# Two graph layers with row norms on one core: the place of three weight loads in ScalarE's program, and the order of TensorE's matmuls within a chunk

**Trace summary.** How to read it: one execution, slowest core, us unless ns; L and a number is a source line. 1 busy time by engine, 2 the same in 40 slices (tenths; PEclk the granted TensorE clock), 3 DMA queues, 4 the chain that set the end, 5 groups by cost and what they waited for, 6 DMA issues and landing times.

```text
span 398.5 us, 7167 instructions
## 1 busy us (share of the span) xinstructions
PE 372.3 (93%) x2840; PEld 280.1 (70%) x2840; DVE 236.2 (59%) x686; ACT 112.7 (28%) x165; POOL 0.9 (0%) x8
## 2 busy tenths in 40 slices
PE   0596899999999999999999999999999999999993
PEld 0485677767676676877754765455988888888883
DVE  4756336253431633336384547936359999999985
ACT  3663435427143162352501320014101000000010
POOL 0000000000000000000000000000000000000000
PEclk9999999999999999999999999999999999999998
DMA  7999999999899689795600000002030000000000
GB/s 295 423 419 417 421 420 419 422 396 365 340 339 389 266 323 416 285 371 214 246 22 5 2 0 2 0 2 85 22 107 28 2 28 26 29 2 26 29 34 22
DMA packets 13424, 76.28 MB, mean 191 GB/s; under 512 B 1488, under 2 KB 2512, under 8 KB 4944
## 3 DMA queue, kind: packets, MB, share of 16 engines
q1 hardware_dynamic: 11664, 73.41, 46.4%
q10 hardware_dynamic: 1728, 2.43, 1.7%
HBM read 71.63 MB, written 4.19 MB: 190 GB/s over the span
## 4 chain that ended last, share of the span: by engine, by line
PE 86%; DMA 8%; DVE 3%; ACT 1%; issue 1%; SPq 0%; ACTq 0%; DVEq 0%
PE ps L518 28%; PE ps L586 27%; PE ps L482 23%; PE ps L535 4%; DMA w1t_sb<-in_w_t 3%; DMA stage<-in_adj_t 3%; PE ps L502 2%; PE ps L509 2%; DMA rows<-in_x 2%; PE ps L493 1%; PE ps L608 1%; DVE a L703 1%; DVE xparts L711 1%; PE ps L466 0%; DVE gparts L753 0%
## 5 line engine op out<-in xcount | busy, mean ns | idle before, releaser
L482 PE MATMUL ps<-xparts,a 128*128 128x256 f16 x1024 | 121.3, 275 | 7.5 <-ACT a L339 5.2
L482 PEld LDWEIGHTS ps<-xparts,a 128*128 128x128 fp8e4 x1024 | 100.5, 99 | 29.4 <-ACT a L339 9.5
L518 PE MATMUL ps<-a,gparts 128*128 128x512 fp8e4 x512 | 116.4, 379 | 0.0
L586 PE MATMUL ps<-stage,a 128*128 128x256 f16 x992 | 109.1, 273 | 0.3 <-DVE rows L892 0.3
L586 PEld LDWEIGHTS ps<-stage,a 128*128 128x128 fp8e4 x992 | 97.0, 98 | 12.0 <-DVE rows L892 0.6
L518 PEld LDWEIGHTS ps<-a,gparts 128*128 128x128 f16 x512 | 50.0, 98 | 55.5 <-issue 2.9
L339 ACT ACTIVATE a<-stage 128x1024 fp8e4<-128x1024 int32 x42 | 43.4, 1050 | 18.9 <-DMA stage<-in_adj_t 18.9
L892 DVE SCALAR_TENSOR_TENSOR rows<-ps,inv,rows 128x128 f32<-128x128 f32 x124 | 43.1, 347 | 5.3 <-PE ps L586 5.2
L443 ACT ACTIVATE std<-mv,cols 128x1 f32<-128x1 f32 x32 | 9.4, 295 | 98.0 <-DVE mv L905 98.0
L703 DVE CAST a<-stage 128x1024 fp8e4<-128x1024 int32 x42 | 28.1, 686 | 11.0 <-DMA stage<-in_adj_t 10.8
L694 DVE TENSOR_TENSOR stage<-stage,a 128x2048 uint32<-128x2048 uint32 x14 | 32.1, 2290 | 0.2
(11 more groups left out here) (70 smaller groups left out, 207.7 us busy)
## 6 DMA issues: line engine op xcount, KB each, us to landing
stage<-in_adj_t SPq DMA_DIRECT2D x42, 1024.0 KB, 9.1
a<-in_adj_t SPq DMA_DIRECT2D x22, 1024.0 KB, 10.2
rows<-in_x SPq DMA_DIRECT2D x4, 512.0 KB, 5.7
x_dram<-rows ACTq DMA_DIRECT2D x8, 256.0 KB, 4.5
xparts<-x_dram SPq DMA_DIRECT2D x2, 1024.0 KB, 4.9
out<-rows SPq DMA_DIRECT2D x7, 256.0 KB, 2.0
out<-rows SPq DMA_DIRECT2D x4, 64.0 KB, 1.6
w1t_sb<-in_w_t ACTq DMA_DIRECT2D x1, 128.0 KB, 12.3
```

Of the source, the lines that this page charges most:

```text
L482: mm = pe.matmul(sums1(s)[:, t, :], a8[:, s, j, t * P:(t + 1) * P], xparts[:, j, :], start=(j == 0 and t % 2 == 0), stop=(j == TILES - 1), ...
L518: mm = pe.matmul(ps[:, acc_bank(g), :], gparts[:, j, part * D:(part + 1) * D], a8[:, g, j, :], start=(first and j == jg * GT and part == 0 ...
L586: mm = pe.matmul(ps[:, P3_BANKS[t % 4], part * 2 * D:(part + 1) * 2 * D], a8[:, t // GT, j, (t % GT) * P:(t % GT + 1) * P], g1parts[:, j, ...
```

**Starting point.**

| | before |
|---|---|
| TensorE matmul busy | 372.3 us, 93% of the span |
| VectorE busy | 236.2 us, 59% |
| ScalarE busy | 112.7 us, 28% |
| TensorE idle until its first matmul | 11.1 us |
| ScalarE cast of half a chunk (L339), mean | 1050 ns |
| VectorE cast of half a chunk (L703), mean | 686 ns |
| VectorE split of `g0` (L753), mean | 751 ns |
| share of the chain of waits on TensorE | 86% |
| share of the chain of waits on DMA | 8% |

**Reference program.**

```python
def layer(h, w_self, w_neigh):
    return relu(h @ w_self.T + (A @ h) @ w_neigh.T)

A = adj.astype(float32)
x = layernorm(x + (x + A @ x))                       # pass 1 over A
h = layer(x, L1_gnn_w_self_0, L1_gnn_w_neigh_0)      # pass 2 over A
x = layernorm(x + layer(h, L1_gnn_w_self_1, L1_gnn_w_neigh_1))   # pass 3 over A
```

**Modification.** ScalarE issues the three weight loads after its cast of chunk 4 of group 0, not after its cast of chunk 7. TensorE waits for VectorE's cast at the head of a chunk, multiplies VectorE's two tiles (8 matmuls), then waits for ScalarE's cast and multiplies ScalarE's two tiles. The flags that open and close the accumulation follow the new order.

```diff
@@ scalar program, group s, chunk c
                     if n >= EARLY:
                         cast(n)
-                    if n == CHUNKS - 1:
+                    if n == 4:
                         act.dma_start(wn0t_sb[:], wn0_t).then_inc(w_in, 16)
                         act.dma_start(ws0t_sb[:], ws0_t).then_inc(w_in, 16)
                         act.dma_start(w1t_sb[:], w1_t).then_inc(w_in, 16)
@@ pass1_chunk(s, c)
-                pe.wait_ge(cast_act, s * CHUNKS + c + 1)
-                pe.wait_ge(cast_dve, s * CHUNKS + c + 1)
                 if s == 0:
                     pe.wait_ge(x_lo, c + 1)
                 elif c == 0 and s > 1:
                     pe.wait_ge(pass1_read, 1 if s == 2 else s)
-                for j in range(c * GT, (c + 1) * GT):
+                by_act, by_dve = range(c * GT, c * GT + ACT_TILES), range(c * GT + ACT_TILES, (c + 1) * GT)
+                pe.wait_ge(cast_dve, s * CHUNKS + c + 1)
+                for j in (*by_dve, *by_act):
+                    if j == by_act[0]:
+                        pe.wait_ge(cast_act, s * CHUNKS + c + 1)
                     for t in range(GT):
 
                         mm = pe.matmul(sums1(s)[:, t, :], a8[:, s, j, t * P:(t + 1) * P], xparts[:, j, :],
-                                       start=(j == 0 and t % 2 == 0), stop=(j == TILES - 1), skip_group_check=True)
+                                       start=(j == by_dve[0] and c == 0 and t % 2 == 0),
+                                       stop=(j == by_act[-1] and c == CHUNKS - 1), skip_group_check=True)
                 if c == CHUNKS - 1:
                     mm.then_inc(pass1_done, 1)
```

**Forecast.** TensorE was taken as the bound from 45.77 us, with arriving chunks and small steps setting the pace before it. An entrance 0.87 us earlier, limited by chunk 12, gave 400.53 - 0.87 = 399.66; expected 399.7 us, range 399.1 to 400.5.

**Outcome.** The kernel needs nearly the same time, 0.27% less.

The changed kernel took 399.38 us (median of 9 runs, 399.06 to 400.33) against 400.53 us (median of 9 runs taken for this comparison, 400.30 to 400.81). The ratio over all these runs is 0.9973, with a 95% interval of 0.9964 to 0.9982 (the two medians alone give 0.9971): it is 0.27% faster. The profiled execution took 399.45 us with a span of 397.5 us, 1.0 us less than before. The changed lines push the later ones down by two or three: the matmul of pass 1 is now L484, the small product L505, VectorE's cast L706.

What follows compares the result with a forecast made beforehand.

Steps and rivals of the forecast that it cites:

- From 45.77 us TensorE is the bound, so a lead at the entrance reaches the end: Dense stretch: TensorE busy 53.60 of the next 54.23 us and all 130 us behind; an earlier start moves the end equally.
- The weights will be there, and the product moves by 1.06 us: First small product before the dense stretch: weights asked for some 7.5 us earlier; product, splits and cast move forward 1.06 us.
- the delay: Group 0: moved weight bytes push chunks 5 to 7 back about 1 us; spare time should absorb ScalarE's 1.4 us issuing.
- The next limit is chunk 12, landing at 44.08: Entrance to the dense stretch: chunk 12's estimated arrival lets TensorE begin at about 44.9 instead of 45.77, gaining 0.87 us.
- ScalarE's half is last, so multiplying VectorE's half first gives 0.37 us: Chunk 12: VectorE's half ready 0.69 us after arrival, ScalarE's 1.06; new order gives 0.37 us where TensorE starves, before 45 us.
- Behind the entrance the new order gives nothing: Behind 45 us: satisfied waits should cost nothing because TensorE has hardly a gap, so the order gains only before it.
- The worst case that was named: Group 0: loads delay chunk 8 and the norm by over 1 us, product no earlier, time 400.9 us; no chance given.

**Why the prediction came near, and where its steps failed.**

The forecast was faster, by 0.87 us, to 399.7 us in a range of 399.1 to 400.5. Measured were 399.38 us, and 1.15 us between the medians; against 29 further runs of the kernel before, with a median of 400.37, it is 0.99, and the profiled spans differ by 1.0.

**Main cause.** The product that waited 1.06 us for the last weight no longer waits; it ends at 42.84 us instead of 43.53, and TensorE, almost without a gap from 45 us on, keeps these 0.69 us to the end. With the weights moved alone the kernel took 399.78 us against 400.37, a ratio of 0.9983 (0.9974 to 0.9992), so this part shows in the times too. The remaining 0.3 us of the profiled 1.0 are shorter handovers: TensorE starts 0.05 us after VectorE's cast instead of 0.14, at several places. With the weights moved and only the two waits swapped, the matmul order left as it was, the handover was 0.05 us as well, and the kernel took 399.36 us, the time of the whole change. That the handovers shorten is read from the traces; in the times, the intervals with and without the swap overlap.

**"From 45.77 us TensorE is the bound, so a lead at the entrance reaches the end": held.** The lead of 0.78 us at the entrance was 0.99 at the long run of pass 3; nothing was given back.

**"The weights will be there, and the product moves by 1.06 us": the mechanism held, the size did not.** It came to 0.69. TensorE's idle time of 1.06 us went, and the product ended 0.91 us behind the matmuls ahead of it, where after the wait it had taken 1.14 from its start. But those matmuls ended at 41.93 us instead of 41.33: 1.06 + 0.23 - 0.60 = 0.69. The step that failed is the delay: the prediction had chunks 5 to 7 about 1 us later and held that spare time would absorb it. Chunks 5 to 7 were cast only 0.08, 0.19 and 0.42 us later; it was chunk 9 that moved by 0.69, from 35.39 to 36.08 us (0.09 of it is that execution's own later opening). In all three profiles with the three weights asked for at chunk 4 it was cast at 36.03 to 36.12, and in the two with them at chunk 7 at 35.23 and 35.39. On ScalarE the square root of group 0's norm stands behind the cast of chunk 9, so the norm moved from 38.68 to 39.36 and took with it TensorE's turning (transposing) of the normed rows, and the product. With the 128 KB weight loaded much later, chunk 9 was cast 0.20 us sooner and the dense stretch began 0.19 us sooner (0.09 of each is an earlier opening), and the kernel took 399.14 us.

**"The next limit is chunk 12, landing at 44.08": wrong.** It took the 2.48 us between chunks 13 and 14 for the step between 12 and 13. After the change ScalarE cast chunk 12 at 43.52 with no DMA wait in front, and chunk 13 came at 46.49, at least 2.97 later. The limit was the chain of splits: ScalarE's, VectorE's, then VectorE's cast, to 44.93.

**"ScalarE's half is last, so multiplying VectorE's half first gives 0.37 us": wrong at the entrance.** There ScalarE's cast ended at 44.58 and VectorE's at 44.93, since VectorE's split stands in front of it. That was so before the change too: 45.18 and 45.63. What the new order brought there is that no second wait is handled behind the one for VectorE's cast.

**"Behind the entrance the new order gives nothing": wrong by 0.23 us.** Between chunks that follow each other satisfied waits indeed cost nothing (three chunks in a row took 5.24 us before and after); where TensorE stood waiting, a second wait behind the one that ended last cost 0.07 to 0.09 us. The new order alone took 400.11 us against 400.37, a ratio of 0.9994 whose interval (0.9985 to 1.0003) includes no change; its trace shows the 0.05 us handover and 0.33 us won by 93 us.

So the closeness is in part luck. The sum was held down to 0.87 us by an arrival of chunk 12 that did not set the start; the product gave less than 1.06 us, the handovers more than nothing, and the two together, 0.99 us, came out near it. The worst case that was named, the loads delaying the norm by over 1 us and so taking the gain away, is the mechanism that cost the product 0.60 us: the norm came 0.68 us later instead of over 1.

**What the new order does besides.** With the weights moved alone, the kernel took 399.78 us. In its profiled execution TensorE stood idle for 2.29 us in front of chunk 8, at the end for ScalarE's half, and the granted clock then fell to 0.50 (1.2 GHz); 16 matmuls took 2.47 us instead of 1.92, and the product was 0.35 us later than with the whole change. With the whole change that idle time was 1.80, and the clock stayed at 1.00. Beginning with VectorE's half is 0.37 us of the difference (its cast takes 0.69 us, ScalarE's 1.06); the rest is mostly the chunk's arrival. On this the page "TensorE: Matmul & The Clock Gate" of the Trainium skill says (Part 1, "What's actually happening") that "the default state is throttled, and activity releases the throttle". The rows agree in that the clock went to half after idleness and came back under work (1.00 again by 39.5 us). What exactly lets it fall stays open: with the third weight late, TensorE idled 2.08 us in front of a chunk and kept its clock, and with the waits swapped it lost it after 2.10. So that the new order keeps the clock up is not shown.

**What to carry to other kernels.**

Before a load is moved ahead, list what else lands in its new time, and follow each delayed arrival through every engine's program order: a small step (here a square root) can hang on a chunk that it doesn't read, because a cast stands in front of it. Load early only what is read early. Where an engine stands starved, look at the gap between the last releaser's end and its start, and try another order of its waits, so that none is still to be handled behind the one that ends last: here that was worth under 0.1 us for each place where the engine stood waiting.

**What the runs showed that was not expected.**

- The gap between a cast's end and TensorE's start was 0.05 us when the wait for that cast came last in the compiled order, and 0.14 when another, already satisfied, came behind it. Swapping the two written waits turned it about for both engines: VectorE's from 0.14 to 0.05, ScalarE's from 0.05 to 0.14.
- The granted clock fell to half in a single stretch of 3 to 4 us in the midst of a busy kernel, some 0.8 us after matmuls had begun again behind 2.29 us without one, and the mean clock of the execution (0.995) did not show it: the kernel before has 0.995 as well.
- Arrivals moved unevenly: with the 128 KB weight left out of the early traffic, chunk 8 came 1.41 us sooner, but chunk 9 only 0.20 (0.09 of each is an earlier opening). Why is not shown.
